# Stores ahead of weights, fetches in one row, and the last norms on VectorE, in a kernel of four conditional layers

### What is the reference?

```python
# layer 0: a feed-forward net picked per sample, then a norm
h = gelu(x @ Wi[idx] + bi[idx])
x = layernorm(h @ Wo[idx] + bo[idx] + x) * gamma[idx] + beta[idx]
# layer 1: norm, norm over tokens, gain and shift from a small net, top 2 of 8 experts
h = layernorm(x) * ln_g + ln_b
h = (h - h.mean(1)) * rsqrt(h.var(1) + 1e-8) * gamma_s + beta_s
gates, idx = top_k(softmax(h @ router_w), 2);  gates /= gates.sum(-1)
x = x + sum_k gates_k * (relu(h @ w1[idx_k] + b1[idx_k]) @ w2[idx_k] + b2[idx_k])
# layer 2: rotation of feature pairs by angles theta, phi of the sample
# layer 3: adapter 128 -> 32 -> 32 -> 128 with an expert per sample
a = gelu(x @ down_W.T + down_b)
a = a @ expert_W[id].T + expert_b[id] + emb[id]
x = layernorm(a @ up_W.T + up_b + x) * ln_gamma + ln_beta
```

### What was edited?

Five things move. On the DMA queue of SyncE, the loads of `w2` wait for the copies of the first half's rows (`a_hrow`), the group 2 and 3 norm rows are loaded ahead of them, and the table `b2_tab` goes behind the first blocks' weights, with a semaphore of its own. On TensorE, ScalarE and VectorE, the second transposition of rows, its store and the source rows come ahead of other work, the groups of layer-3 expert products are reordered around `inverse`, and 4 instead of 12 filler matmuls follow. One power over groups 2 and 3 together becomes two. At the end GpSimd fetches all of the second half's rows without powers between them; one power then serves units 1 to 3, and the root and Newton step on VectorE serve the last three units. The last layer's norms are two VectorE operations per sample that read PSUM and write the output, in place of one on ScalarE and two on VectorE. The last two units are interleaved on TensorE.

```diff
...
         ve3 = sb("ve3", [P, 2 * GS])
         rs3 = sb("rs3", [P, 2 * GS])
-        nmr3 = sb("nmr3", [P, 2 * GS])
         place_of = lambda u: UNITS[u][0] % (2 * GS)
-        sd3 = sb("sd3", [P, 2])
-        nr3 = sb("nr3", [P, 2])
-        last_two = slice(place_of(NU - 2), place_of(NU - 1) + 1)
+        sd3 = sb("sd3", [P, GS])
+        nr3 = sb("nr3", [P, GS])
+        LATE = NU - 3
+        late = slice(place_of(LATE), 2 * GS)
         by_gate = sb("by_gate", [P, HB, TOPK, P])
         assert NG * TOPK * GS * D <= 2 * W0_SLOTS * FF
         y_in = w0_place[:, 0:NG * TOPK * GS * D].rearrange("p (g k t d) -> p g k t d", g=NG, k=TOPK, t=GS)
         rot = x_sb
         by_sample = lambda t: t[:].rearrange("p i k d -> p (i k) d")
-        u_a, z3, zg3, o3 = by_sample(z0), by_sample(zg), by_sample(zg3), by_sample(z1)
+        u_a, zg3, o3 = by_sample(z0), by_sample(zg3), by_sample(z1)
         u_b = xbT[:].rearrange("p i (k d) -> p (i k) d", k=GS)
...
                 if b == 8:
                     load_rows0(1)
+                if b == 12:
+                    load_rows0(2)
             sp.dma_start(w3[:], l3_w.rearrange("e o a -> o e a")).then_inc(l_w3, 16)
+            load_rows0(3)
+            sp.wait_ge(a_hrow, 1)
             load_w2(0, E1 // 2)
-            load_rows0(2)
-            load_rows0(3)
+            sp.wait_ge(a_hrow, 2)
             load_w2(E1 // 2, E1)
-            sp.dma_start(b2_tab[:], exp_b2.rearrange("(o e) d -> o e d", o=1).to_broadcast([P, E1, D]))\
-                .then_inc(l_w2, 16)
             sp.wait_ge(v_bias, 1)
...
             for n in range(WRING - 1):
                 load_w1(n)
+            sp.dma_start(b2_tab[:], exp_b2.rearrange("(o e) d -> o e d", o=1).to_broadcast([P, E1, D]))\
+                .then_inc(l_b2, 16)
             for k in range(NBLK):
...
                     .then_inc(g_rstd[kind], 1)
 
-            def power_both():
-                pool.wait_ge(v_var[0], NG)
-                g_.tensor_tensor(rstd[:, 0].rearrange("p i k -> p (i k)"), veps[:, 0].rearrange("p i k -> p (i k)"),
-                                 half_wide[:], ALU.pow).then_inc(g_rstd[0], 1)
-
             def hot_tiles(h):
...
                     fetch_row(*row_)
 
-            def power3(u):
-                pool.wait_ge(v_var3, u + 1)
-                g_.tensor_tensor(rs3[:, there(u)], ve3[:, there(u)], minus_half[:, 0:UNITS[u][1]], ALU.pow)\
-                    .then_inc(g_rstd3, 1)
+            def power3(us, places):
+                pool.wait_ge(v_var3, us[-1] + 1)
+                g_.tensor_tensor(rs3[:, places], ve3[:, places], half_wide[:, places], ALU.pow).then_inc(g_rstd3, 1)
 
...
             power(2, 0)
             power(2, 1)
+            power(0, 2)
             hot_tiles(0)
...
                 gather(n)
                 if n == 2:
-                    power_both()
-                if n == 4:
+                    power(0, 3)
+                if n == 3:
                     power(1, 2)
...
                 if 0 <= i < len(first_half):
                     fetch_row(*first_half[i])
-            power3(0)
+            power3([0], there(0))
             stored(1)
-            fetch(2)
-            power3(1)
-            fetch(3)
-            fetch(4)
-            power3(2)
-            fetch(5)
-            fetch(6)
-            power3(3)
-            power3(4)
+            for u in range(HG, NU):
+                fetch(u)
+            power3(range(1, LATE), slice(0, 2 * GS))
 
...
             e = expert0(0)
             for b in range(NB):
+                if b == NB - 1:
+                    store_rows(1)
                 act.wait_ge(p_up, b + 1)
...
                 a_.activation(hot_blk[:, :, 0, :], hot_tmp[:], ACT.Identity, scale=part_f[:, 0:1]).then_inc(a_hot, 1)
 
-            store_rows(1)
             hot_rows(0)
...
                               bias=cols[0:A, R_DB:R_DB + 1]).then_inc(a_gelu3, 1)
 
-            def norm3(u):
-                act.wait_ge(v_nmr3, u + 1)
-                if earlier(u) is not None:
-                    act.wait_ge(v_o3, earlier(u) + 1)
-                for k in unit(u):
-                    i = place(u) + k
-                    last = a_.activation(z3[:, i, :], o3_bank[u][:, k * P:(k + 1) * P], ACT.Identity,
-                                         bias=nmr3[:, i:i + 1], scale=rs3[:, i:i + 1])
-                last.then_inc(a_z3, 1)
-
             act.wait_ge(v_exp, 1)
             transposed(0, 1)
             transposed(1, 2)
             e = block_expert(0)
             for k in range(NBLK):
+                if k == 1:
+                    transposed(2, 4)
                 hidden(k, e)
                 if k + 1 == BL:
                     act.wait_ge(v_exp, 2)
                 if k + 1 < NBLK:
                     e = block_expert(k + 1)
                 for m in pairs_at(k):
-                    transposed(2 * m, 2 * m + 2)
+                    if m > 1:
+                        transposed(2 * m, 2 * m + 2)
                 if k == 5:
...
                 if k == 40:
                     gelu3(0)
-                if k == 45:
-                    norm3(0)
-            evac_uT(1)
-            gelu3(1)
-            norm3(1)
-            evac_uT(2)
-            gelu3(2)
-            for u in range(3, NU):
+            for u in range(1, NU - 2):
                 evac_uT(u)
                 gelu3(u)
-                if u < NU - 1:
-                    norm3(u - 1)
+            evac_uT(NU - 2)
+            evac_uT(NU - 1)
+            gelu3(NU - 2)
+            gelu3(NU - 1)
             a_.activation(warm[:, 4, :], ones_row[:], ACT.Sqrt).then_inc(ac, 1)
             act.wait_ge(v_var3, NU)
-            a_.activation(sd3[:], ve3[:, last_two], ACT.Sqrt).then_inc(a_sd3, 1)
+            a_.activation(sd3[:], ve3[:, late], ACT.Sqrt).then_inc(a_sd3, 1)
 
...
                     x_transposes(g + 1)
                 up(b)
+                if b == NB - 2:
+                    rank(0)
+                if b == NB - 1:
+                    rows_back(1)
                 if b < 4:
...
                 if b == 13:
                     route(1)
-                if b == 14:
-                    rank(0)
-                if b == 15:
-                    rows_back(1)
             down(NB - 1)
...
 
             experts3(0)
+            experts3(1)
             inverse(0, 0, KT)
-            experts3(1)
             experts3(2)
             experts3(3)
-            keep_warm(12, bank[6], ident[:])
+            keep_warm(4, bank[6], ident[:])
 
...
             def l3_residual(u):
                 for v in used_by(o3_bank, u):
-                    pe.wait_ge(a_z3, v + 1)
+                    pe.wait_ge(v_cen3, v + 1)
                 for k in unit(u):
...
                 if k == BEHIND:
                     pe.wait_ge(v_l0, NG)
-                    pe.wait_ge(l_w2, 16 * (E1 + 1))
+                    pe.wait_ge(l_w2, 16 * E1)
                 if k == BL + BEHIND:
...
             pe.wait_ge(v_y, NBLK)
             pe.wait_ge(a_gT, turned(NBLK - 1))
-            for u in range(1, NU):
+            for u in range(1, NU - 2):
                 l3_T(u)
                 l3_down(u)
                 l3_residual(u)
                 l3_up(u)
+            l3_T(NU - 2)
+            l3_down(NU - 2)
+            l3_residual(NU - 2)
+            l3_T(NU - 1)
+            l3_up(NU - 2)
+            l3_down(NU - 1)
+            l3_residual(NU - 1)
+            l3_up(NU - 1)
 
...
 
             def l0_spread_shift(g):
-                dve.wait_ge(g_rstd[0], min(g, 2) + 1)
+                dve.wait_ge(g_rstd[0], g + 1)
                 dve.wait_ge(v_l0, g + 1)
...
 
             def centred3(u):
-                do(v_.scalar_tensor_tensor(out=zg3[:, place(u), :], in0=o3_bank[u][:, 0:P],
-                                           scalar=mv3[:, place(u), 0:1], in1=g3, op0=ALU.subtract, op1=ALU.mult))
-
-            def root_of_last_two():
-                r, v = rs3[:, last_two], ve3[:, last_two]
+                for k in unit(u):
+                    i = place(u) + k
+                    last = v_.scalar_tensor_tensor(out=zg3[:, i, :], in0=o3_bank[u][:, k * P:(k + 1) * P],
+                                                   scalar=mv3[:, i, 0:1], in1=g3, op0=ALU.subtract, op1=ALU.mult)
+                last.then_inc(v_cen3, 1)
+
+            def late_roots():
+                r, v = rs3[:, late], ve3[:, late]
                 dve.wait_ge(a_sd3, 1)
...
 
             def scaled3(u):
+                if u == 0:
+                    dve.wait_ge(g_rstd3, 1)
+                elif u < LATE:
+                    dve.wait_ge(g_rstd3, 2)
                 if earlier(u) is not None:
                     dve.wait_ge(s_out[earlier(u)], 16)
-                v_.scalar_tensor_tensor(out=o3[:, place(u), :], in0=zg3[:, place(u), :],
-                                        scalar=rs3[:, place(u):place(u) + 1], in1=be3, op0=ALU.mult, op1=ALU.add)\
-                    .then_inc(v_o3, 1)
-
```

(66 more changed lines are left out.)

### What does the profiler show before the change?

How to read it: one execution, slowest core, us unless ns; L and a number is a source line. 1 busy time by engine, 2 the same in 40 slices (tenths; PEclk the granted TensorE clock), 3 DMA queues, 4 the chain that set the end, 5 groups by cost and what they waited for, 6 DMA issues and landing times.

```text
span 203.6 us, 5784 instructions
## 1 busy us (share of the span) xinstructions
PE 178.9 (88%) x1438; PEld 166.6 (82%) x1438; DVE 104.8 (52%) x514; ACT 113.0 (56%) x348; POOL 104.1 (51%) x118
## 2 busy tenths in 40 slices
PE   6999999998895979998999999997998986398870
PEld 5899999997794879998999999997987985267640
DVE  6304969869939556668314545443430462221374
ACT  3654687577315539676576866754764562222262
POOL 5225426201088775445377777777741103777810
PEclk9999999999759999999999999999999999856996
DMA  6999999967983254787877787888773212132211
GB/s 188 290 316 322 330 337 329 267 194 187 339 228 108 56 150 120 207 219 213 210 193 198 182 279 200 222 205 248 179 212 110 69 52 79 39 103 55 72 32 51
DMA packets 40490, 37.60 MB, mean 185 GB/s; under 512 B 4497, under 2 KB 31019, under 8 KB 40459
## 3 DMA queue, kind: packets, MB, share of 16 engines
q1 hardware_dynamic: 33435, 29.32, 49.3%
q0 software_dynamic: 2496, 5.12, 11.3%
q10 hardware_dynamic: 4528, 2.81, 4.6%
HBM read 32.11 MB, written 5.11 MB: 183 GB/s over the span
## 4 chain that ended last, share of the span: by engine, by line
PE 56%; POOL 15%; issue 9%; DMA 8%; DVE 7%; ACT 2%; DVEq 0%; ACTq 0%; POOLq 0%
PE bank L793 52%; POOL w_place L515 8%; DMA h_rows<-h_row 3%; DVE x L1203 3%; DMA small<-in_small 2%; PE bank L964 2%; DVE st L1178 2%; POOL got L504 2%; POOL rstd L484 2%; DMA got<-h_rows,src_i 2%; POOL g_exp L534 1%; DMA slot_rows<-y_blk 1%; POOL rs L528 1%; PE bank L881 1%; POOL rstd L489 1%
## 5 line engine op out<-in xcount | busy, mean ns | idle before, releaser
L714 ACT ACTIVATE hid<-bank,small 128x128 f32<-128x128 f32 x184 | 52.6, 371 | 33.7 <-PE bank L793 33.2
L504 POOL DMA_INDIRECT got<-h_rows,src_i x46 | 45.1, 980 | 26.3 <-PE bank L793 9.5
L793 PE MATMUL bank<-gotT,w_now 128*128 128x128 f32 x368 | 49.9, 279 | 4.9 <-ACT gotT L703 2.3
L793 PEld LDWEIGHTS bank<-gotT,w_now 128*128 128x128 f32 x368 | 44.7, 192 | 7.4 <-issue 3.8
L793 PE MATMUL bank<-w,hid 128*128 x368 | 48.3, 275 | 0.0
L793 PEld LDWEIGHTS bank<-w,hid 128*128 128x128 f32 x368 | 44.7, 192 | 0.0
L515 POOL DMA_INDIRECT w_place<-slot_rows,slot_i x32 | 31.0, 969 | 21.3 <-issue 8.0
L1394 DVE TENSOR_TENSOR y_blk<-bank,b_tab 128x128 f32<-128x128 f32 x46 | 13.4, 291 | 37.7 <-PE bank L793 37.0
L654 ACT ACTIVATE act<-bank,small 128x128 f32<-128x128 f32 x64 | 18.3, 370 | 10.1 <-PE bank L793 10.1
L793 PE MATMUL bank<-xT,w_place 128*128 128x128 f32 x128 | 17.3, 278 | 0.0
L793 PE MATMUL bank<-w_place,act 128*128 128x128 f32 x128 | 17.2, 278 | 0.0
(11 more groups left out here) (207 smaller groups left out, 245.6 us busy)
## 6 DMA issues: line engine op xcount, KB each, us to landing
w_now<-in_exp_w SPq DMA_DIRECT2D x46, 256.0 KB
w_place<-in_l_wi SPq DMA_DIRECT2D x16, 256.0 KB, 5.7
w_place<-in_l_wo SPq DMA_DIRECT2D x16, 256.0 KB, 6.2
slot_rows<-y_blk SPq DMA_DIRECT2D x46, 64.0 KB
rows<-in_l_rows SPq DMA_DIRECT2D x16, 128.0 KB, 5.0
w<-in_exp_w SPq DMA_DIRECT2D x8, 256.0 KB, 6.5
x_sb<-in_x ACTq DMA_DIRECT2D x4, 256.0 KB, 5.5
h_rows<-h_row ACTq DMA_DIRECT2D x4, 256.0 KB, 5.5
```

The lines of the kernel that those rows point to most:

```text
L504: g_.indirect_dma_start(got[:, n % RING, :], None, h_dram[n // BL], bass.IndirectOffsetOnAxis(ap=src_i[:, n:n + 1], axis=0))\
L714: last = a_.activation(hid[:, n % HRING, c, :], hid_bank(n)[:, c * P:(c + 1) * P], ACT.Relu, bias=cols[:, bass.ds(e * FC + (R_B1 + c), 1)])
L793: return t_.matmul(out_, lhsT, rhs, start=start, stop=stop)
```

### How long did it take before?

| what | value |
|---|---|
| median of 3 runs | 207.5 us (206.29 to 211.93) |
| profiled execution, its own time | 205.32 us |
| its span | 203.6 us, mean granted TensorE clock 0.95 |
| busy: TensorE, ScalarE, VectorE, GpSimd | 88%, 56%, 52%, 51% |
| chain that ended last | TensorE 56%, GpSimd 15%, issue 9%, DMA 8%, VectorE 7% |
| granted clock, slices 50.9 to 56.0 and 56.0 to 61.1 us | 0.7, 0.5; 0.9 or more before and after |
| store of 256 KB rows, and store of 256 KB output, to landing | 5.5 us, 2.3 us (medians) |
| last block's result stored, first fetch of the second half | landed 169.95 us, begun 170.78 us |

### What happened to the run time?

Run time went down by 1.3%.

| | before | after |
|---|---|---|
| median of 26 executions | 208.87 us (205.36 to 214.2) | 208.76 us (202.45 to 213.57) |
| ratio, of the executions named below | | 0.987, 95% interval 0.9813 to 0.9927 |
| profiled execution, its own time | 205.32 us | 204.82 us |
| its span, mean granted TensorE clock | 203.6 us, 0.95 | 203.1 us, 0.941 |

The medians agree to 0.1 us because in either kernel 13 of the 26 executions took more than 209 us, so that the median falls between two groups. The ratio takes of each kernel only the executions within 1.5% of its own fastest and shows a gain of 1.3%, about 2.7 us.

A forecast was written before the change was run, and what follows sets the result against it. Two chains through GpSimd, in front and tail, were taken to bound the kernel, with TensorE close behind and nearly gapless between. Front 2.8 and tail 1.6 gave 4.4 us off 207.5; with profiled execution below that median, 202.5 us, between 199 and 206.

The forecast's parts named there:

- 2.8 in the front: Front, up to the gather TensorE waits for: 2.1 us from sooner source rows, 0.6 us more from the split power.
- 1.6 in the tail: Tail, second half's fetches: two powers of 1.04 and 0.73 us plus turnarounds go, so the last fetch comes 1.6 us sooner.
- the main sum: Whole kernel: the front's and tail's gains together take 4.4 us off 207.5 us.
- the rival: First four blocks: fewer fillers leave TensorE at 1.2 GHz, 8.5 us more, partly absorbed; about 209 us; chance of slower 0.06.
- the main case: Whole kernel: front and tail gains reach the end, giving 202.5 us; chance of over 2% faster 0.58.

### Why was the prediction wrong?

The forecast was 202.5 us, from 207.5 less 4.4 (2.8 in the front, 1.6 in the tail) and a little more since the profiled execution lay below that median. Measured were 208.76 us against 208.87, with a ratio of 0.987 (0.9813 to 0.9927); the executions below 209 us, half of either kernel's, fell by 2.0 us.

**The main cause: the change spends most of its front gain itself, on index products that come later and on fillers that are too few.** The index products (`inverse`) give the source rows that the first gather needs; the fillers are matmuls of no use that keep TensorE busy ahead of the first blocks. With 20 fillers added in the tail, the changed kernel took 204.24 us; with the index products moved ahead again and twelve front fillers instead of four as well, it took 201.91 (ratios to the kernel before 0.9906 and 0.9748). Times in the front are counted from TensorE's transposes of the second group's normed rows, near 36 us, since executions differ by up to 2.7 us at their start. So counted, the fifth block came at 34.52 us instead of 36.25. Taken apart, with single traces, the order gave 1.9 us against the profiled execution of the changed kernel (37.65 to 35.79), but 0.3 to 0.7 against four other traces with the same front; the fillers gave 1.4 more (to 34.40). Against those four, the two mended kernels (34.40 and 34.52) gained 1.5 to 2.1 by both together.

The tail's gain was lost as well: of 1.9 us at the last fetch 1.5 reached the last unit, and a longer way from there to the end took 1.5 (7.35 us before, 8.89 after). And the median of all executions hardly moved because it falls between two groups of 13 executions each, of which the longer one fell by 0.4 us only (the eighth step below).

1. *Holding the second weights back lets the store of rows land sooner, so that it no longer limits the first gather.* Right for the change as made: the store landed after 4.5 us instead of 6.44 and left the chain. That it would start about 1 us sooner was wrong: it was issued at 48.62 us, against 48.33 before, which is 0.3 us sooner when counted from the transposes. With the index products put back, the first gather waited for the store again.

2. *Source rows at about 52.6 us, 2.1 us gained at the first gather.* This step failed. The source rows came at 54.67, and the first gather moved from 55.65 to 54.97, 0.7 us (1.3 counted from the transposes). I had looked only at VectorE's order, where they move ahead of the block experts. They also need the index products, and the change put three things ahead of those: ScalarE's store ahead of the last activation (TensorE waited 1.41 us for it), the rank ahead of a down product (0.63 us idle), and a group of expert products of about 0.9 us. With the first and the last of these put back, the first gather started at 53.82 us.

3. *Fewer fillers leave TensorE at half the clock for four blocks, at a chance of 0.06.* The mechanism was named, but its price was set at eight products doubling in four blocks, and it got no share in the main sum. In fact the clock was 0.63 and 0.69 from 55 to 65 us and 0.67 from 70 to 75. The kernel before had 0.50 while its fillers ran, up to 60 us, and 0.98 and 1.00 behind them. Three of the first four blocks took 2.04, 1.71 and 2.05 us for eight products instead of 1.10 to 1.16. From the first gather to the fifth block the changed kernel took 19.12 us (17.51 to 17.99 in four other traces with the same front), against 17.41 before. With the index products sooner and four fillers it was 18.28, with twelve 16.67. So the rival and the main case were no alternatives: a part of the rival came true and ate a part of the gain.

4. *Front: 2.8 us in all.* In the profiled execution the fifth block came 0.45 us later, counted from the second group's transposes (37.65 us against 37.20). In four other traces with the same front it came 0.7 to 1.2 us sooner (36.04 to 36.52). With the order and the fillers mended, it came 2.7 us sooner, so the size that I had read from the chain was nearly there to be had. Each of these is 0.2 us too good, since the change delays the transposes themselves by that much. The held-back weights could be a rival cause, since they load beside the gathers, and TensorE waited 1.64 us for a gather that took 5.84 us to land. But the mended kernel holds them back just the same.

5. *Between front and tail TensorE is nearly gapless, so what the front gains reaches the end.* The reason was too strong, since from the fifth block to the first fetch the traces took 95.30 to 98.85 us, with waits of blocks for their first weights in it. What it was used for holds in the main: in the two kernels with fillers in the tail this stretch was 96.59 and 97.04 us, so 1.3 of 1.7 us were left at the first fetch. The medians differed by 2.3 us, of which these two profiles account for 1.4.

6. *The last fetch 1.6 us sooner, and the end with it.* The first half is right: counted from the first fetch, the last one began at 18.90 us instead of 20.83. The second half failed: the stretch from the first fetch to the end was 32.86 us against 32.82, and with the tail's part of the change alone it took 33.09, at a ratio of 1.0026. I had taken GpSimd for the tail's only limit, with TensorE hidden. The share of the tail's chain on TensorE rose from 7.7% to 50.2%. TensorE took 2.07 and 1.91 us for the gate products of units 2 and 3 (the first two of the second half's five), at half the clock behind a wait of 3.07 us. It had been as slow before (2.08 and 1.91), but there the last units' fetches came later still. Unit 4's products thus began 18.21 us after the first fetch, as before (18.18), though their last fetch had begun 1.2 us sooner. This withheld some 0.8 us: with 20 fillers in the waits for the rows of these two units they began at 17.46, and the stretch was 32.05. It is not what ate the 1.5 us, since the last unit's gate products did begin that much sooner (23.97 us after the first fetch against 25.47).

7. *Nothing more in the tail, the interleaving hidden.* This step failed, and here the 1.5 us went. From the start of the last unit's gate products to its gelu it is 2.16 us instead of 1.42, as another unit's products stand between, for whose gelu TensorE waits 0.69 us: 0.74 lost. Behind the roots stand four scale operations of 1.14 us in all instead of two of 0.61: 0.53 lost. The last store is 0.25 us longer behind the last operation. Together that is 1.5 us. It is read from traces, and no run put the interleaving or the scale operations back, but it repeats: in all seven traces with the changed tail in which the clock recovered, it took 8.8 to 8.9 us from those gate products to the end, with fillers or without, and 7.35 before.

8. *The starting point.* The median of 207.5 us came from three executions; 26 gave 208.87. The time of either kernel hangs on whether TensorE's clock recovers in the tail: the two profiled executions in which it stayed at half to the end took 211.93 and 211.56 us, with 38.70 and 39.48 us from the first fetch, against 31.95 to 35.55 in the other eight. The changed kernel's executions above 209 us had a mean granted clock of 0.89 to 0.92, those below it 0.93 to 0.95. A forecast of the median needed a term for that, and had none. With fillers in two or three waits of the tail, none of 22 executions took more than 206.26 us.

Open: the two halves of the change alone gave ratios of 1.0017 and 1.0026, the whole 0.987, and the two profiles of before and after differ by only 0.5 us. That the halves help each other isn't shown. Why the clock recovers in the tail of some executions and not of others isn't shown either.

### What carries over to other kernels?

Ahead of a forecast, follow the operation that is to come sooner back through every engine that feeds it, not only the engine on whose list it was moved: here the source rows hung on ScalarE and TensorE, where the same change had put work ahead of them. When the waits of a chain are taken off one engine, look up at what clock and with how much slack the next one runs behind it, and price the stretch from there. Fillers are part of the schedule: put them into the waits that precede work on the path, so many that they end before the data lands, and judge them by the spread of the times as well as by their median.

### What did the runs show of the hardware?

The spread of the times goes with TensorE's pace at three places. At the start, eight products take about 2.07 us until about 6 us in six traces and about 11 us in four; the second group's transposes come at 35.7 to 36.7 us in the six and at 37.9 to 38.4 in the four. The row of the granted clock reads 1.00 there all the same, so the length of the products is the surer sign. In the first blocks the stretch from the first gather to the fifth block took 16.67 to 19.12 us, and 16.67 where the clock had recovered to 0.80 and 1.00. In the tail the stretch from the first fetch to the end took 31.95 to 39.48 us. The Trainium skill, in "TensorE: Matmul & The Clock Gate", section "What's actually happening", says that the throttled state is the default and that activity releases it. The traces agree: TensorE waited 3.07 us for the first rows fetched for the second half, the next eight products took 2.07 us, and with 13 fillers in that wait they took 1.16. The same page's section "HAM oscillation — how this bites in real kernels" says that waits for transfers between short runs of matmuls throttle the array again; here 13 fillers in one wait only brought the next wait, 1.89 us, behind which the clock was 0.65.

A few matmuls of no use can steady a kernel: 20 of them in two waits brought twelve executions to between 202.17 and 206.26 us, where the kernel before took 204.31 to 214.12 on the same chip and the changed kernel without them 202.45 to 213.57 on others. Five more in a third wait ran past the landing of the rows that they waited for, and the tail's stretch was 32.78 us with them and 32.05 without.
